# Another order of the setup pieces in a gated cross-attention and expert kernel

**Profiler page.** How to read it: one execution, slowest core, us unless ns; L and a number is a source line. 1 busy time by engine, 2 the same in 40 slices (tenths; PEclk the granted TensorE clock), 3 DMA queues, 4 the chain that set the end, 5 groups by cost and what they waited for, 6 DMA issues and landing times.

```text
span 1154.1 us, 20592 instructions
## 1 busy us (share of the span) xinstructions
PE 1102.0 (95%) x6972; PEld 1005.1 (87%) x6972; DVE 684.7 (59%) x1199; ACT 523.4 (45%) x809; POOL 320.0 (28%) x396
## 2 busy tenths in 40 slices
PE   6889999999999999889999899999999999999996
PEld 6689999999999999688888789988989999998985
DVE  4466777777777776635356653356633363335773
ACT  5365555556666665432333443225523322323551
POOL 4335666666666666430001000001000010001000
PEclk9899999999999999979999999999999999999999
DMA  9841222222222121135226442236452225224640
GB/s 335 292 146 56 74 74 74 73 80 85 74 73 86 64 73 52 44 119 184 93 75 238 149 141 73 79 115 236 154 183 74 74 79 165 75 74 154 214 165 17
DMA packets 66365, 135.19 MB, mean 117 GB/s; under 512 B 4059, under 2 KB 4201, under 8 KB 66213
## 3 DMA queue, kind: packets, MB, share of 16 engines
q1 hardware_dynamic: 61317, 120.31, 31.0%
q0 software_dynamic: 4720, 12.83, 2.9%
q10 hardware_dynamic: 176, 0.07, 0.0%
HBM read 101.42 MB, written 34.49 MB: 118 GB/s over the span
## 4 chain that ended last, share of the span: by engine, by line
PE 84%; issue 4%; DVE 3%; ACT 2%; DMA 2%; POOL 1%; ACTq 0%; DVEq 0%; POOLq 0%; SPq 0%
PE sc L1808 12%; PE sc L1809 12%; PE sc L1810 12%; PE acc L1808 12%; PE acc L1810 11%; PE acc L1809 11%; PE tp L1835 4%; PE sc L1860 2%; PE tp L1875 1%; PE tp L1810 1%; PE tp L1808 1%; PE tp L1809 1%; PE tp L1913 1%; PE sc L1815 1%; ACT ctxTh L985 1%
## 5 line engine op out<-in xcount | busy, mean ns | idle before, releaser
L1154 ACT ACTIVATE hid<-sc,b1T 128x320 f32<-128x320 f32 (+2 forms) x169 | 88.1, 524 | 311.0 <-PE sc L1810 238.1
L862 POOL DMA_INDIRECT out_dram<-xr x27 | 26.9, 998 | 610.9 <-DVE xr L1711 605.3
L1648 DVE CAST hidT1h<-hid 128x256 fp32r<-128x256 f32 (+2 forms) x64 | 24.7, 385 | 139.7 <-ACT hid L1154 133.8
L701 POOL TENSOR_TENSOR s<-s,mx 128x1232 f32<-128x1232 f32 x32 | 72.3, 2260 | 47.5 <-DVE mx L1365 47.4
L710 POOL TENSOR_TENSOR s<-s,rden 128x1232 f32<-128x1232 f32 x32 | 72.0, 2252 | 32.4 <-DVE rden L1414 32.4
L1808 PE MATMUL acc<-xnTl,WqTh 128*128 128x256 f32 x256 | 74.8, 292 | 1.6 <-DVE xnTl L1422 1.6
L1810 PE MATMUL acc<-xnTh,WqTh 128*128 128x256 f32 x256 | 72.4, 283 | 0.0
L1809 PE MATMUL acc<-xnTh,WqTl 128*128 128x256 f32 x256 | 72.3, 283 | 0.0
L1648 DVE CAST hidT0h<-hid 128x256 fp32r<-128x256 f32 (+2 forms) x64 | 24.7, 386 | 79.3 <-ACT hid L1154 79.3
L947 ACT ACTIVATE PT0h<-tp 128x512 fp32r<-128x512 f32 x48 | 28.5, 595 | 84.8 <-PE tp L1835 84.7
L1808 PE MATMUL sc<-hBT0l,W11h 128*128 128x320 f32 (+2 forms) x192 | 61.7, 321 | 1.7 <-ACT hid L1154 1.5
(11 more groups left out here) (305 smaller groups left out, 3684.2 us busy)
## 6 DMA issues: line engine op xcount, KB each, us to landing
raw_w<-in_L_ffn_w_dram SPq DMA_DIRECT2D x64, 1024.0 KB, 6.5
dispatched_rows<-row SPq DMA_DIRECT2D x1, 10320.0 KB, 33.6
xr<-dispatched_rows SPq DMA_DIRECT2D x7, 1290.0 KB, 8.0
x_in<-in_x_dram SPq DMA_DIRECT2D x16, 512.0 KB, 4.9
row<-in_x_dram SPq DMA_DIRECT2D x16, 512.0 KB, 3.7
out_dram<-row SPq DMA_DIRECT2D x16, 512.0 KB, 2.8
raw_w<-in_L_xattn_Wkv_w_dram SPq DMA_DIRECT2D x2, 1024.0 KB, 9.0
b2b<-in_L_ffn_b_dram SPq DMA_DIRECT2D x8, 256.0 KB, 4.7
```

The source lines that it names most:

```text
L701: pool.tensor_tensor(st, st, mx[p][:, t, :].unsqueeze(2).to_broadcast([P, HEADS, KEYS]), ALU.subtract).then_inc(s_shifted, 1)
L862: pool.indirect_dma_start(out_flat, bass.IndirectOffsetOnAxis(ap=xr[odd][:, b, C_TOK:C_TOK + 1].bitcast(I32), axis=0), xr[odd][:, b, 0:D], ...
L1154: act.activation(dst, up_out(j, k, h, alone), ACT.Relu, bias=b1T[:, bass.ds(col + j, 1)]).then_inc(hid_made, 2 // parts_of(k))
L1648: dve.tensor_copy(hi, hid_of(j, k)).then_inc(hid_hi, 1)
```

**Timings so far.**

- time before, median of 3 runs: 1157.02 us (1154.66 to 1158.31)
- profiled execution: its time, span: 1155.95 us, 1154.1 us
- TensorE (PE) busy: 1102.0 us (95%)
- VectorE (DVE), ScalarE (ACT), GpSimd (POOL) busy: 59%, 45%, 28%
- chain that ended last: PE 84%, issue 4%, DVE 3%, ACT 2%, DMA 2%, POOL 1%
- main loop's first matmul: 65.32 us

**Task.**

```python
x = x + tanh(g_xattn) * xattn(layernorm(x), ctx, fside, mask)   # 16 heads of 32, 77 keys
#   q = x Wq^T + bq ; k, v = ctx Wkv^T + bkv
#   softmax(q k / sqrt(32) + fside + (0 or -inf by mask)) v, then Wo, bo
x = x + tanh(g_ffn) * moe(layernorm(x))
#   expert = argmax(softmax(x gate_w^T + gate_b)), at most 640 tokens each
#   relu(x w1 + b1) w2 + b2, times the gate's probability
```

**Change tried.** Nothing is computed otherwise, but pieces of the three `head` programs change places. On VectorE the second x's statistics go ahead of the first lower query parts and `sides` behind them. On TensorE the first two score tiles take their bias matmuls last instead of first, so that only those wait for `sides`; the transposes of the second x go between the score tiles, the second queries behind the scores, and the transposes of the value weights behind those. ScalarE follows: uppers of x between the score copies, the value weights' copies behind the second queries. The tanh of the gates and the product with it go to the end.

```diff
@@ ScalarE, head
-                for t in range(GT):
-                    for q in range(2):
-                        scores_out(t, q)
+                scores_out(0, 0)
                 xnT_upper(0)
+                scores_out(0, 1)
+                scores_out(1, 0)
                 xnT_upper(1)
+                scores_out(1, 1)
                 exponentials(0)
+                q_upper(0)
+                exponentials(1)
+                q_upper(1)
                 for c in range(DC):
                     weight_copy(2, c)
-                exponentials(1)
-                q_upper(0)
-                q_upper(1)
                 for b in range(BATCH):
                     values_copy(b)
                 normalise_x()
-                act.wait_ge(sides_loaded, 16 * N_SIDES)
-                act.activation(gt[:, :], gin[:, :], ACT.Tanh).then_inc(gates_made, 1)
...
                         values_upper(b, r)
+                act.wait_ge(sides_loaded, 16 * N_SIDES)
+                act.activation(gt[:, :], gin[:, :], ACT.Tanh).then_inc(gates_made, 1)
@@ VectorE, head
                 keys_low(DC - 1)
-                sides()
+                stats_of_x(1, (0, 1))
                 q_lower(0)
                 q_lower(1)
-                stats_of_x(1, (0, 1))
+                sides()
                 _, row_max, _, _, sums, xnT_lower, q_lower, *_ = start
+                xnT_lower(0)
                 row_max(0)
+                xnT_lower(1)
                 row_max(1)
-                xnT_lower(0)
-                xnT_lower(1)
                 sums(0)
...
-                dve.wait_ge(gates_made, 1)
-                dve.tensor_scalar(tgbo[:, :], tgbo[:, :], gt[:, 0:1], None, ALU.mult).then_inc(tgbo_made, 1)
...
                         values_lower(b, r)
+                dve.wait_ge(gates_made, 1)
+                dve.tensor_scalar(tgbo[:, :], tgbo[:, :], gt[:, 0:1], None, ALU.mult).then_inc(tgbo_made, 1)
@@ TensorE, scores
                             pe.wait_ge(kb_hi, QH * DC)
-                            pe.wait_ge(sides_made, 1)
...
+                    sides_last = is_fixed(I) and g == 0 and t == 0
                     for mm in range(2):
                         m = 2 * q + mm
-                        pe.matmul(sc[q][:, mm, 0:QK], ones_r[:, :], bias_parts[:, batch, :],
-                                  start=True, stop=False, skip_group_check=True)
+                        if not sides_last:
+                            side_values(q, mm, False)
                         last = three(sc[q][:, mm, 0:QK], qT, KB, lambda z: z[:, m, t * P:(t + 1) * P],
-                                     lambda z: z[:, batch, m, :], False, True)
-                    last.then_inc(sc_full[q], 1)
+                                     lambda z: z[:, batch, m, :], sides_last, not sides_last)
+                    if not sides_last:
+                        last.then_inc(sc_full[q], 1)
+                    elif q == 1:
+                        pe.wait_ge(sides_made, 1)
+                        for first in range(2):
+                            side_values(first, 0, True)
+                            side_values(first, 1, True).then_inc(sc_full[first], 1)
+
+                def side_values(q, mm, last):
+
+                    return pe.matmul(sc[q][:, mm, 0:QK], ones_r[:, :], bias_parts[:, batch, :],
+                                     start=not last, stop=last, skip_group_check=True)
@@ TensorE, head
-                for t in range(GT):
-                    for q in range(2):
-                        scores(t, q)
+                scores(0, 0)
+                scores(0, 1)
+                xn_t(0)
+                scores(1, 0)
+                xn_t(1)
+                scores(1, 1)
+                queries(0)
+                queries(1)
                 for c in range(DC):
                     set_up("wT", 2, c)
-                xn_t(0)
-                xn_t(1)
-                queries(0)
-                queries(1)
                 for b in range(BATCH):
                     set_up("v", b)
```

**Estimate beforehand.** TensorE was taken to set the time in the setup, 26 to 65 us. Low clock: 2.4 + 0.9 + 1.6 - 1 - 1 = 2.9, about 2.5 us after drain, high clock up to 3 more; forecast 1153.4 us, range 1150.5 to 1157.2.

**Effect.** The kernel needs nearly the same time, 0.30% less.

The changed kernel takes 1152.34 us (median of 20 runs, 1145.94 to 1157.59), the kernel before, on the same chip, 1155.84 us (20 runs, 1152.56 to 1161.43). The ratio is 0.9970, with a 95% interval of 0.9956 to 0.9985: about 3.5 us faster. The profiled execution has a span of 1150.0 us, against 1154.1 before.

What follows compares the result with a forecast made beforehand.

Steps and rivals of the forecast that it cites:

- the forecast's two cases: TensorE's clock in setup: low, about 2.5 us gained; staying high, 16 to 32 score matmuls give up to 3 us more.
- the lower parts come 2.4 us earlier: VectorE, setup: second x's statistics, about 1.8 us in all, replace the bias rows' 4.2 ahead of the lower query parts.
- the forecast's terms up to there: Setup: lower query parts 2.4 us earlier, most of ScalarE's wait gone (0.9), less 1 us waiting for the bias rows.
- the 0.91 us wait: TensorE's wait at 35.67: mostly gone, 0.9 us in the sum, with ScalarE's normalisation of x done when first scores come.
- The bias rows: VectorE, setup: end near 32, so four added bias matmuls wait 1 us at the low clock, 2.4 at the high.
- The wait ahead of the second queries: TensorE, setup: the 1.57 us wait goes, with transposes of x between the scores; 1.6 us in the sum.
- the value matmuls: TensorE, setup: with value weights behind the queries, they wait about 1 us for ScalarE's copies, an estimate.
- the transposes of x in the slow stretch: TensorE, setup: transposes of x that now fall in the low-clock stretch cost about 1 us more.
- The feared way out: Two idle stretches keep the clock low into the second queries' 48 matmuls: 4.5 us more, 1159.5 us; slower given 0.08.
- the loop simply carries the gain: Main loop: should carry the setup's gain to the end; gates and later engines have slack.

**Why the prediction was right as a whole and wrong in its main term.**

The forecast was 1153.4 us, 3.6 below the 1157.0 then known of the kernel before; measured are 1152.34 against 1155.84, 3.5 us less. The range held the time. The gain lies between the forecast's two cases, 2.5 us with the clock low as long as before and up to 3 more with it high. That it meets 3.6 so closely is luck, as the interval of the measured gain reaches from about 1.7 to 5.1 us. And the largest term of the sum was no gain by itself.

- **The main cause.** TensorE waits less in the setup. From the end of the first queries to the main loop the kernel before took 39.23 us, in which TensorE was busy 30.47, and the changed one 34.93, busy 28.97 (the rows below, before and after). Of the 4.30 us, 2.8 are idle time that is gone (8.76 to 5.96), and 1.5 are the same 161 matmuls at a mean granted clock of 0.89 instead of 0.85; the changed kernel was 0.26 us late at the start of the stretch, so its loop comes 4.04 us earlier.

```profile
26.09:65.32 39.23, 30.47 (x161) 24.28 (x161) 20.84 (x47) 18.04 (x38) 11.25 (x10) 0.85 0.68 241
```

```profile
26.35:61.28 34.93, 28.97 (x161) 22.73 (x161) 20.03 (x48) 18.43 (x37) 11.25 (x10) 0.89 0.77 271
```

  Two pieces of the change do this, and each alone brought about as much: with the statistics and the query parts ahead of the bias rows and the first bias matmuls last, the kernel took 1153.03 us against 1155.78 (0.9979); with only the second x, the second queries and the value weights in the new order, it took 1153.26 us against 1155.78 (0.9976).
- **Shown of the first piece: it gains by the statistics.** ScalarE ran the normalisation of the second x ahead of its first score copy, and TensorE's second half of the scores needs the copies of the first. The normalisation was late because VectorE's statistics for it stood behind the bias rows and the query parts. The change computes the statistics first, at 24.58 instead of 30.15, and the normalisation is through by 29.9 instead of 35.1. The number that shows it: with the bias rows behind the query parts and the bias matmuls last, the kernel takes 1153.03 us (0.9979 of before, 0.9968 to 0.9990) with the statistics ahead of the query parts and 1157.07 us (1.0011 of before, 0.9995 to 1.0027) with them behind the bias rows, each against the kernel before on its own chip. The intervals don't overlap. The second half of the scores starts at 33.21 in the one and at 37.43 in the other, and the main loop at 61.04 and 66.42. With the normalisation moved behind the first two score copies and nothing else changed, the second half followed the first without a wait and the kernel took 1152.52 us against 1155.42 (0.9982, 0.9965 to 1.0000): the same way, but by the time alone not clear of the noise.
- **The step that failed: "the lower parts come 2.4 us earlier" as a gain by itself.** The lower parts came 1.85 us earlier, as the statistics ahead of them took 2.14 us and not 1.8, and VectorE began them 0.25 us late. But an earlier start of the first scores only lengthens the next wait while the normalisation stays late. With matmuls added to the kernel before, the first half of the scores ran at the high clock and was done at 33.3, and TensorE then waited 2.28 us for ScalarE and began the second half at 35.62, as before. With the statistics behind the bias rows the first scores started at 28.10 instead of 30.29, and the second half at 37.43 instead of 35.67, 1.76 us later, by as much as its normalisation was late; the loop began 1.1 us later than before. The early start pays together with the early normalisation: with both, the second half came 2.46 us earlier, and the forecast's terms up to there, 2.4 + 0.9 - 1, make 2.3. The prediction did name the normalisation, but priced it by the 0.91 us wait that the timeline shows at 35.67. That was only the rest that was left after TensorE, at the low clock, had used up most of the wait.
- **Right in the main: the bias rows and the order.** The bias rows were forecast to end near 32 with a wait of 1 us at the low clock: their matmuls start at 32.11 after 1.08. The wait ahead of the second queries shrank from 1.57 to 0.42 us, and the value matmuls got a new one of 1.22, forecast at about 1. With the second x, the second queries and the value weights in the new order and nothing else of the change, the loop came 26.78 us behind the start of the second half of the scores; with the old order, the statistics early and the clock high as well there, 27.83. So the order is worth about 1.1 us of setup. One term here was mis-sized and one was left out: the transposes of x in the slow stretch were to cost 1 us more and cost about 0.35 (four of them took 0.71 us at the low clock and 0.36 at the high one), and the 0.82 us wait ahead of the transposes of the value weights, which the new order removes, was not in the sum (the matmuls behind it started 0.1 us after ScalarE's last score copy had ended).
- **Between its two cases: the clock.** The forecast had a low clock as long as before (2.5 us gained) or a high one (up to 3 more). In the profiles the granted clock was low from about 29.3 to 39.6 us before, and from about 29.5 to 36.3 after. With matmuls added in the changed kernel's two idle stretches it stayed at 1.00 there, the second queries began at 36.81 instead of 38.41, and the loop at 60.12 instead of 61.28. So the low clock in the scores still costs the changed kernel some 1.2 us of setup. Whether the change itself brings the clock up earlier, or chance did, one profile of each kernel does not show. The feared way out, a low clock through the second queries, did not come: their 48 matmuls run 0.12 us apart. Its price does not follow from its own terms either: 48 times 0.09 us is 4.3, and 1157.0 - 2.5 + 4.5 is 1159.0, not 1159.5.
- **Not shown: that the loop simply carries the gain.** The setup's lead in the two profiles is 4.04 us and the end's 4.1, but in between it is 3.7 at the second body, 2.1 at the third, and 1.5 when the expert stage begins to write (613.71 against 612.18). GpSimd's first shift in the third body, before and after, and the stretch of the changed kernel in which the lead was lost:

```profile
128.61 2.27 POOL L701 TENSOR_TENSOR s<-s,mx 128x1232 f32<-128x1232 f32 x1
```

```profile
126.48 2.28 POOL L701 TENSOR_TENSOR s<-s,mx 128x1232 f32<-128x1232 f32 x1
```

```profile
108.00:112.00 4.00, 3.75 (x29) 3.55 (x28) 2.58 (x9) 2.46 (x5) 3.39 (x5) 0.92 0.01 2
112.00:116.00 4.00, 4.00 (x13) 3.10 (x13) 2.19 (x5) 0.00 (x0) 2.51 (x4) 0.65 0.00 0
```

  In this stretch the clock fell in the changed kernel, at about 111.4, and in the profile of the kernel before it did not (1.00 from 108 to 124 us). This fall cost 1.6 us. It comes in one profile and not in another, and more differs later: the changed kernel with added matmuls had the earliest loop of all, at 60.12, and took 1156.69 us, where the profiled execution of the changed kernel took 1151.78. So what the change brings is told by the medians, 3.5 us with an interval of about 1.7 to 5.1 (0.15% and 0.44% of 1155.84), and not by the ends of two profiles.

How the 3.5 us divide between the early statistics and the new order stays open in the times: the half with the statistics alone gave 0.9979, the half with the order alone 0.9976, the whole 0.9970, with intervals that overlap. Both halves take from the same stretch, so they need not add up. In the half with the order alone the second half of the scores started at 35.52, held by the late normalisation as before, so most of the gain also comes without the early statistics, as far as these times tell. Of its gain of about 1.2 to 4.4 us (the interval) only the 1.05 us of the order are accounted for; that the earlier high clock gives the rest is argued from one profile. Moving the gates to the end was not run by itself.

Two places of the Trainium skill bear on this. Its page "PSUM — Partial Sum Buffer", section "Engine vs sequencer instructions", says that the queue of ScalarE is strictly first in, first out. The trace agrees: in the kernel before with added matmuls the first two score tiles were done by 33.3, and their copies began only at 34.90, behind the normalisation. The Trainium skill's page "TensorE: Matmul & The Clock Gate", section "A second HAM failure mode: psum-queue depth-cycling", tells of another kernel in which TensorE idles briefly between groups of matmuls often enough that the clock swings between its two levels. What this case shows around the first scores is a single fall and rise: in the changed kernel the clock fell at about 29.5, behind an idle stretch of 2.07 us, and was low through a second one of 1.08 us; when both were filled it stayed high.

**What to carry to other kernels.**

Before pricing a wait, ask what each engine on the way does ahead of the awaited instruction: an instruction with a late input at the head of an in-order engine holds everything behind it, here a normalisation behind which TensorE waited 0.9 to 4.2 us for the copies of finished scores. A wait in a timeline is only the time by which the awaited engine is still behind when the waiting one arrives, so removing the wait ahead of it may gain nothing until the awaited work moves as well. Compute early what starts a chain through several engines, here 1.8 us of statistics that lead through GpSimd to ScalarE and TensorE.

**What was not expected of the hardware.**

TensorE's low clock ended at different places in programs that are nearly the same up to there. Behind idle stretches of 1.8 to 4.2 us ahead of the first scores the granted clock fell from 1.00 to 0.50 in every run without added matmuls. It was high again at about 32 us with the early statistics alone, 33 with the new order alone, 36 in the changed kernel and in the one with the normalisation moved, 39.6 in the kernel before, and 42.5 with the statistics behind the bias rows. So single profiles of kernels that differ by a few microseconds of waits also differ by one to two microseconds of clock.

In the main loop the clock fell in the changed kernel at about 111.4, just behind 16 matmuls of 8 columns each and a wait of 0.25 us, and stayed low for a while with TensorE busy all the time (100% from 112 to 116 us at 0.65). The profiles of the early statistics alone, the new order alone and the changed kernel with added matmuls show the same fall, each once and behind the same matmuls, but of other bodies of the loop, at about 137.8, 166.3 and 327.8. In the other bodies up to 450 us the same matmuls bring no fall. Why one does is not shown.
